# Every second pair's gathered rows are added by VectorE instead of by an identity product on TensorE

## The chip, the core and the metric

The kernel runs on one core of a Trainium2 chip. The metric is the device time in microseconds, from one launch to its end. Engines are named as the profile names them: PE is TensorE (PEld its weight loads), DVE is VectorE, ACT is ScalarE, POOL is GpSimd, SP is SyncE, which here only issues DMAs.

## The reference, cut to what matters

A graph of 6,250 nodes with 256 features and 100,000 edges, sorted by their target node `dst`. Three message rounds run over all edges; each takes, per target node, the maximum over its incoming edges.

```python
# round 0
e = relu((x[dst] - x[src]) @ theta_w.T + theta_b + x[src] @ phi_w.T + phi_b)
x = layernorm(x + segment_max(e, dst))
# rounds 1 and 2, he = 64 features per edge
hv = x @ W_in + b_in
for W, b in ((W_u0, b_u0), (W_u1, b_u1)):
    m = relu(concatenate([hv[src], he], -1) @ W + b)
    hv = where(has_in, segment_max(m, dst) + hv, hv)
x = layernorm(x + relu(hv @ W_ro + b_ro))
```

## The kernel before

**Layout of the edges.** The sorted edges are cut into 128 runs, one for each partition, of 782 edges each (`STEPS`). Step t handles edge t of all 128 partitions. Two steps are a *pair*, and a pair is also a *group* (`GS` = 2): 391 pairs in a round. Since a product with the node features does not depend on the target, it is computed once for each node before a round and stored in a table in HBM; a step then only gathers 128 table rows of 256 floats (1 KB each) by `src`.

**One pair in rounds 1 and 2.** (1) POOL issues two indirect DMAs (L590), one for each step, into a ring of `G` = 38 slots in SBUF (`gath`); a pair therefore reuses the slots of the pair 19 before it. (2) PE makes, in one PSUM bank, the product of the pair's 64 edge features with `W_u` (L867, 128x512) and adds the gathered rows by a product with the identity matrix (L869), for which it first waits for the rows (`wait_rows`). Both are fp32, and each shows as two MATMUL rows in the trace. The last one raises `group_summed`. There are six banks (`EDGE_BANKS`), so PE runs at most six pairs ahead of DVE. (3) DVE waits for `group_summed` and runs two states (L415), one for each step: `hist[s] = max(hist[s-1] + lift[t], edges)`, a running maximum that `lift` resets where a new target begins. The second state of a pair raises `state_done`, which frees the bank for PE. (4) After 8 steps, SP writes the 8 states to HBM (L529, 1 MB); the `hist` ring has room for three such chunks. ACT loads the edge features (L648) and handles one node tile every 16 steps (`back`, L762, L764 and L660).

**What sets the order.** Every engine has its own instruction queue and goes on when the semaphores that it waits for have the counts written in the program. POOL's wait ahead of a gather (L580) is for `group_summed` of the pair whose slots it reuses.

**Round 0** has the same frame, but its edges need no edge-feature product: from pair 25 on, one identity product (L846) a pair copies the gathered rows into a bank, out of three. After each round a phase with no edges follows, in which POOL gathers the maxima (L617) and PE, ACT and DVE make the next table.

Of the kernel before, what the change touches and what calls it, by code (L numbers as in the profile page):

```python
# [5 lines left out]
P = 128  # L6
NODES, EDGES, D, ED = 6250, 100000, 256, 64
# [4 lines left out]
STRIDE = TURNS * BODY  # L12
SLOTS = P * STEPS
GS = 2
GROUPS = STEPS // GS

G, H = 38, 24
# [6 lines left out]
NHE = 4  # L24
# [13 lines left out]
SPILL, SPILL_TILE = 12, 32  # L38
# [10 lines left out]
def gnn_kernel(nc, a):  # L49
# [10 lines left out]
    flat = lambda t: t.rearrange("p k f -> p (k f)")  # L60

    ctx = ExitStack()
    with ctx:
        def sb(name, shape, dt=f32):
            return ctx.enter_context(nc.sbuf_tensor(name, shape, dt))

        def sem(name):
            return ctx.enter_context(nc.semaphore(name))
# [5 lines left out]
        he_sb = sb("he_sb", [P, NHE, HC // 2 * P])  # L74
# [16 lines left out]
        w_e = [sb(f"w_e{r}", [P, 2 * D]) for r in range(2)]  # L91
# [4 lines left out]
        ident = sb("ident", [P, P])  # L96
# [59 lines left out]
        edge_bank = lambda r, t: edge_ps[:, t // 2 % EDGE_BANKS[r], :]  # L156
# [22 lines left out]
        group_summed = sem("group_summed")  # L179
        state_done = sem("state_done")  # L180
# [36 lines left out]
        def groups_to(s):  # L217
            return s // STRIDE * GROUPS + min(s % STRIDE // GS + 1, GROUPS)

        def real(t):  # L220
            return t < STEPS

        def in_spill(s):
            return G <= s < RAW

        def ring_place(s):
            return s if s < G else s - SPILL

        def pairs_in_slot(s):
            at = ring_place(s) // 2  # L230
            steps = [2 * q if 2 * q < G else 2 * q + SPILL for q in range(at % (G // 2), at + 1, G // 2)]
            return sum(real(step % STRIDE) for step in steps)

        def slot_filled(s):
            return gathered[ring_place(s) % G // 2]

        def edge_rows(s):
            if in_spill(s):
                return spill[:, s - G:s - G + 2, :]
            at = ring_place(s) % G  # L240
            return gath[:, at:at + 2, :]
# [49 lines left out]
        def _(dve):  # L291
            V = nc.vector
# [106 lines left out]
            def edge_maxima(r):  # L399
                for t in range(STEPS):  # L400
                    s = r * STRIDE + t
                    if s == 0:
                        for written, n in all_written(staged_written, 1):
                            dve.wait_ge(written, n)
                    if r == 0 and t == WEIGHTS_AT:
                        weights_and_biases()
                    if r == 0 and t % BODY == 0:
                        pick_rows(col_no[:, :])
                    if s % SC == 0 and s >= H:
                        dve.wait_ge(stored[s // SC % NS], 16 * stores(s // SC - NS))  # L410
                    if s % GS == 0:
                        dve.wait_ge(group_summed, groups_to(s))
                    V.drain()  # L413
                    edges = edge_bank(r, t)[:, t % 2 * D:(t % 2 + 1) * D]
                    state = V.scalar_tensor_tensor(hist[:, s % H, :], hist[:, (s - 1) % H, :], lift[:, t:t + 1], edges,  # L415
                                                   ALU.add, ALU.max)
                    if s % GS == GS - 1:
                        state.then_inc(state_done, 1)
                    if r == 0 and t % BODY == BODY // 2 - 1:
                        i = t // BODY  # L420
                        find_ends(i + 1, node_no[:, 0:1], end_row[:, i:i + 1], float(P))
                        if i == EARLY_TURNS:
                            bias_columns()
# [141 lines left out]
        def _(pool):  # L565
# [9 lines left out]
            def gather_edges(r):  # L575
                for t in range(STEPS):
                    s = r * STRIDE + t
                    if s % GS == 0 and s >= RAW:
                        before = ring_place(s) - G
                        pool.wait_ge(group_summed, groups_to(before if before < G else before + SPILL))  # L580
                    if s == RAW:
                        pool.wait_ge(edges_loaded, 16 * len(edge_loads))
                        for written, n in all_written(staged_written, 1):
                            pool.wait_ge(written, n)
                    if in_spill(s):
                        pool.indirect_dma_start(spill[:, s - G, :], None, a["x"],
                                                bass.IndirectOffsetOnAxis(src_sb[:, t:t + 1], 0)
                                                ).then_inc(spilled[(s - G) // 2], 16)
                    else:
                        pool.indirect_dma_start(gath[:, ring_place(s) % G, :], None, a["x"] if s < RAW else tables[r],  # L590
                                                bass.IndirectOffsetOnAxis(src_sb[:, t:t + 1], 0)
                                                ).then_inc(slot_filled(s), 16)
# [163 lines left out]
        def _(pe):  # L756
            T = nc.tensor
# [72 lines left out]
            def wait_rows(s):  # L830
                pe.wait_ge(slot_filled(s), 2 * 16 * pairs_in_slot(s))
# [24 lines left out]
            def messages(r):  # L856
                for g in range(GROUPS):
                    c = (r - 1) * HE_CHUNKS + g * GS // HC
                    if g * GS % HC == 0:
                        pe.wait_ge(he_loaded[c % NHE], 16 * (c // NHE + 1))  # L860
                    if g * GS >= 2 * EDGE_BANKS[r]:
                        pe.wait_ge(state_done, r * GROUPS + g - 2 * EDGE_BANKS[r] // GS + 1)
                    for t in range(g * GS, (g + 1) * GS, 2):
                        s = r * STRIDE + t
                        bank = edge_bank(r, t)
                        at = s % HC // 2 * P
                        T.matmul(bank, he_sb[:, c % NHE, at:at + P], w_e[r - 1][:, :], start=True, stop=False)  # L867
                        wait_rows(s)
                        last = T.matmul(bank, ident[:, :], flat(edge_rows(s)), start=False, stop=True)  # L869
                    last.then_inc(group_summed, 1)  # L870
                    if g % (BODY // GS) == BODY // GS // 4:
                        back(r * TILES + g // (BODY // GS))
# [19 lines left out]
            for r in range(ROUNDS):  # L892
# [9 lines left out]
                at = (r * STRIDE + STEPS - 1) % H  # L902
                for h in range(KH):
                    last = T.transpose(join_ps[0][:, h * P:(h + 1) * P], hist[:, at, h * P:(h + 1) * P], ident[:, :])
                last.then_inc(fix_turned, 1)
                pe.wait_ge(fix_scanned, KH * (r + 1))
                for h in range(KH):
                    last = T.transpose(join_ps[1][:, h * P:(h + 1) * P], fix_T[:, h, :], ident[:, :])
# [51 lines left out]
```

## Time and profile before

| | us |
|---|---|
| median of 3 runs | 3833.73 (3826.96 to 3835.83) |
| the profiled execution's own time | 3834.09 |
| its span, first to last instruction | 3832.3 |
| mean granted TensorE clock, as a share of 2.4 GHz | 0.832 |

The time of the profiled execution lies 0.4 us above the median, so its rows can be taken for the runs. A row of the profile gives a group of instructions with count, busy time and the idle time of the engine ahead of it, with what ended that idle time; "remote" stands where the profile found no instruction that ended it close before. The ends of matmuls are modelled in the profile, their starts are recorded.

### The profile page before, as it was taken

What the parts mean: (1) busy time and instruction counts of PE and PEld (TensorE: products, weight loads), DVE (VectorE), ACT (ScalarE), POOL (GpSimd) and SP (SyncE); (2) the same over time, 40 slices, a digit from 0 to 9 for tenths busy, and PEclk for the clock granted to TensorE, in tenths of its full rate; (3) what the DMA queues carried; (4) which work ended last, traced back from release to release, by engine and by line L of the source; (5) the groups of instructions that cost most, each with busy time, mean ns of one, the idle gap of its engine ahead of it and who ended that gap; (6) DMA issues with size and microseconds to landing.
All of it is one profiled execution on the core that took longest, in us unless ns stands there. A gap on an engine that the chain in (4) does not pass through costs nothing.

```text
span 3832.3 us, 24361 instructions
## 1 busy us (share of the span) xinstructions
PE 2670.1 (70%) x6466; PEld 1263.4 (33%) x6466; DVE 1455.2 (38%) x3424; ACT 200.4 (5%) x447; POOL 2377.7 (62%) x2508
## 2 busy tenths in 40 slices
PE   4866565556655767777777777775778877777776
PEld 3632222222222523333333333352333333333335
DVE  0454544454445513333333323321333333333336
ACT  1100000000001500000000000010000000000004
POOL 5456666666664466666666666456666666666644
PEclk7977777676777878889988888887898899999888
DMA  5545555555554656656666656565666666666554
GB/s 199 182 154 183 203 198 197 191 193 192 186 185 152 198 167 216 212 200 212 211 220 206 231 196 207 195 221 168 221 219 224 215 211 221 219 211 229 196 187 124
DMA packets 261239, 762.06 MB, mean 199 GB/s; under 512 B 54675, under 2 KB 107774, under 8 KB 224622
## 3 DMA queue, kind: packets, MB, share of 16 engines
q0 software_dynamic: 120048, 327.78, 28.7%
q1 hardware_dynamic: 87678, 353.79, 23.2%
q10 hardware_dynamic: 53376, 78.93, 6.7%
q8 instruction: 54, 0.88, 0.1%
q14 instruction: 83, 0.68, 0.1%
HBM read 413.88 MB, written 346.40 MB: 198 GB/s over the span
## 4 chain that ended last, share of the span: by engine, by line
PE 46%; another core or an unknown queue 23%; DVE 13%; issue 12%; DVEq 2%; DMA 2%; ACT 1%; POOL 0%; ACTq 0%; SPq 0%; POOLq 0%
PE edge_ps L869 15%; PE edge_ps L867 15%; DVE hist L415 11%; PE edge_ps L846 7%; PE edge_ps L762 4%; PE side_ps L762 2%; PE edge_ps L770 1%; DVE junk L346 1%; DVEq L345 1%; DVEq L413 1%; ACT x_sb L702 0%; DVE hist L450 0%; ACT gath L702 0%; PE side_ps L880 0%
## 5 line engine op out<-in xcount | busy, mean ns | idle before, releaser
L590 POOL DMA_INDIRECT gath<-table,src_sb x2296 | 2177.6, 948 | 1219.7 <-issue 625.4
L415 DVE SCALAR_TENSOR_TENSOR hist<-hist,lift,edge_ps 128x256 f32<-128x256 f32 x2346 | 1125.9, 480 | 2075.2 <-remote 1025.3
L867 PE MATMUL edge_ps<-w_e,he_sb 128*128 128x512 f32 x1564 | 930.9, 680 | 529.9 <-DVE hist L415 333.0
L869 PE MATMUL edge_ps<-gath,ident 128*128 128x512 f32 x1564 | 892.2, 653 | 29.2 <-issue 16.2
L846 PE MATMUL edge_ps<-gath,ident 128*128 128x512 f32 x732 | 495.2, 803 | 375.2 <-DVE hist L415 282.0
L867 PEld LDWEIGHTS edge_ps<-w_e,he_sb 128*128 128x128 f32 x1564 | 305.7, 212 | 1005.1 <-issue 678.5
L869 PEld LDWEIGHTS edge_ps<-gath,ident 128*128 128x128 f32 x1564 | 331.0, 212 | 466.6 <-issue 448.5
L846 PEld LDWEIGHTS edge_ps<-gath,ident 128*128 128x128 f32 x732 | 160.5, 244 | 642.1 <-DVE hist L415 412.0
L660 ACT COPY hv_sb<-side_ps 128x256 f32<-128x256 f32 x147 | 54.8, 373 | 3263.7 <-remote 2714.4
L617 POOL DMA_INDIRECT gath<-runs,end_row x147 | 144.4, 982 | 79.2 <-issue 42.6
L770 PE MATMUL edge_ps<-dst_f,onehot 128*128 128x512 f32 x200 | 91.6, 587 | 30.5 <-issue 17.2
L762 PE MATMUL edge_ps<-x_sb,hv_sb 128*128 128x256 f32 x196 | 51.4, 429 | 52.7 <-issue 25.6
L770 PEld LDWEIGHTS edge_ps<-dst_f,onehot 128*128 128x128 f32 x200 | 42.4, 225 | 103.6 <-issue 83.3
L762 PE MATMUL edge_ps<-w_ro,hist 128*128 128x256 f32 x196 | 54.8, 428 | 25.2 <-issue 13.4
L762 PE MATMUL edge_ps<-w_n,hist 128*128 128x256 f32 x196 | 53.1, 420 | 18.5 <-ACT hist L689 11.6
L599 POOL DMA_INDIRECT fix_rows<-runs,fix_from x3 | 2.8, 946 | 96.5 <-DMA runs<-hist 96.5
L762 PEld LDWEIGHTS edge_ps<-x_sb,hv_sb 128*128 128x128 f32 x196 | 42.3, 218 | 61.5 <-issue 26.7
L762 PE MATMUL edge_ps<-w_in_n,hist 128*128 128x256 f32 x196 | 53.9, 407 | 0.0
L762 PE MATMUL edge_ps<-x_sb,back_T 128*128 128x256 f32 x200 | 49.4, 392 | 6.4 <-issue 6.1
L346 DVE TENSOR_SCALAR_CACHE_REDUCE junk<-edge_ps,node_no 128x782 f32<-128x782 f32 x49 | 50.6, 1032 | 4.5
L762 PEld LDWEIGHTS edge_ps<-w_ro,hist 128*128 128x128 f32 x196 | 39.5, 213 | 35.4 <-ACT hist L689 15.4
L762 PE MATMUL side_ps<-w_in_n,back_T 128*128 128x256 f32 x196 | 50.5, 380 | 0.0
(136 smaller groups left out, 1157.1 us busy)
## 6 DMA issues: line engine op xcount, KB each, us to landing
runs<-hist SPq DMA_DIRECT2D x285, 1024.0 KB
he_sb<-in_he ACTq DMA_DIRECT2D x194, 256.0 KB
gath<-table,src_sb POOLq DMA_INDIRECT x2296
table<-hist SPq DMA_DIRECT2D x72, 256.0 KB
back_T<-x1T ACTq DMA_DIRECT2D x98, 128.0 KB
runs<-hist SPq DMA_DIRECT2D x33, 256.0 KB
x_sb<-in_x SPq DMA_DIRECT2D x49, 128.0 KB
back_T<-msgT ACTq DMA_DIRECT2D x49, 128.0 KB
```

Of the source, the lines that this page charges most:

```text
L345: V.drain()
L346: V.tensor_scalar(junk[:, :], query_ps[:, 0:STEPS], nodes, 0.0, ALU.is_lt, ALU.add, accum_out=counts[:, 1:2])
L413: V.drain()
L415: state = V.scalar_tensor_tensor(hist[:, s % H, :], hist[:, (s - 1) % H, :], lift[:, t:t + 1], edges, ALU.add, ALU.max)
L590: pool.indirect_dma_start(gath[:, ring_place(s) % G, :], None, a["x"] if s < RAW else tables[r], bass.IndirectOffsetOnAxis(src_sb[:, t:t + ...
L617: pool.indirect_dma_start(rows(u)[:, k, :], None, runs[0:SPARE, :], bass.IndirectOffsetOnAxis(end_row[:, lo + k:lo + k + 1], 0)).then_inc( ...
L660: A.copy(hv_sb[:, n % TILES, :], back_ps(n)).then_inc(back_kept, 1)
L762: last = T.matmul(to, left, right, start=(m == 0), stop=(bias is None and m == len(terms) - 1))
L770: last = T.matmul(query_ps[:, lo:hi], onehot[:, :], dst_f[:, lo:hi], start=True, stop=True)
L846: last = T.matmul(edge_bank(0, t), ident[:, :], flat(edge_rows(t)), start=True, stop=True)
L867: T.matmul(bank, he_sb[:, c % NHE, at:at + P], w_e[r - 1][:, :], start=True, stop=False)
L869: last = T.matmul(bank, ident[:, :], flat(edge_rows(s)), start=False, stop=True)
```

## The change

In rounds 1 and 2 every second pair (the odd ones, 195 in a round) no longer has its identity product. For such a pair PE makes the edge product alone and raises `group_summed` after it, without waiting for the rows. DVE waits for the rows and for `group_summed`, adds the bank to the rows in the gather ring in SBUF (one `tensor_tensor` of 128x512), and its two states then read that sum in SBUF instead of PSUM. The even pairs are done as before. Since DVE now reads slots of the ring, POOL's wait ahead of a gather, for all pairs and all three rounds, is now for `state_done` instead of `group_summed`.

```diff
+        def rows_on_vector(s):
+            return s >= STRIDE and s // 2 % 2 == 1
...
-                    if s % GS == 0:
+                    if t % 2 == 0 and rows_on_vector(s):
+                        dve.wait_ge(slot_filled(s), 2 * 16 * pairs_in_slot(s))
+                    if t % 2 == 0:
                         dve.wait_ge(group_summed, groups_to(s))
+                    if t % 2 == 0 and rows_on_vector(s):
+                        V.tensor_tensor(flat(edge_rows(s)), edge_bank(r, t), flat(edge_rows(s)), ALU.add)
                     V.drain()
-                    edges = edge_bank(r, t)[:, t % 2 * D:(t % 2 + 1) * D]
+                    if not rows_on_vector(s):
+                        edges = edge_bank(r, t)[:, t % 2 * D:(t % 2 + 1) * D]
+                    else:
+                        edges = edge_rows(s - t % 2)[:, t % 2, :]
                     state = V.scalar_tensor_tensor(hist[:, s % H, :], hist[:, (s - 1) % H, :], lift[:, t:t + 1], edges,
                                                    ALU.add, ALU.max)
...
-                        pool.wait_ge(group_summed, groups_to(before if before < G else before + SPILL))
+                        pool.wait_ge(state_done, groups_to(before if before < G else before + SPILL))
...
-                        T.matmul(bank, he_sb[:, c % NHE, at:at + P], w_e[r - 1][:, :], start=True, stop=False)
-                        wait_rows(s)
-                        last = T.matmul(bank, ident[:, :], flat(edge_rows(s)), start=False, stop=True)
+                        alone = rows_on_vector(s)
+                        last = T.matmul(bank, he_sb[:, c % NHE, at:at + P], w_e[r - 1][:, :], start=True, stop=alone)
+                        if not alone:
+                            wait_rows(s)
+                            last = T.matmul(bank, ident[:, :], flat(edge_rows(s)), start=False, stop=True)
```

## Rows read from the trace of the kernel before

**Rows 1.** The page: busy time by engine, and the chain's shares.

```profile
PE 2670.1 (70%) x6466; PEld 1263.4 (33%) x6466; DVE 1455.2 (38%) x3424; ACT 200.4 (5%) x447; POOL 2377.7 (62%) x2508
...
PE 46%; another core or an unknown queue 23%; DVE 13%; issue 12%; DVEq 2%; DMA 2%; ACT 1%; POOL 0%; ACTq 0%; SPq 0%; POOLq 0%
PE edge_ps L869 15%; PE edge_ps L867 15%; DVE hist L415 11%; PE edge_ps L846 7%; PE edge_ps L762 4%; PE side_ps L762 2%; PE edge_ps L770 1%; DVE junk L346 1%; DVEq L345 1%; DVEq L413 1%; ACT x_sb L702 0%; DVE hist L450 0%; ACT gath L702 0%; PE side_ps L880 0%
```

**Rows 2.** Rounds 0 to 2: us, then busy (count) of PE, PEld, DVE, ACT, POOL.

```profile
110.00:1215.00 1105.00, 676.92 (x1487) 298.54 (x1485) 549.86 (x1386) 32.45 (x72) 695.36 (x731) 0.76 0.55 187
1336.00:2469.00 1133.00, 844.83 (x1806) 359.62 (x1805) 375.02 (x782) 18.25 (x49) 734.32 (x776) 0.87 0.61 208
2574.00:3717.00 1143.00, 883.81 (x2004) 396.93 (x2002) 375.61 (x783) 18.26 (x49) 736.30 (x778) 0.88 0.62 211
```

**Rows 3.** Groups of instructions in round 1, the same window.

```profile
L590 POOL DMA_INDIRECT gath<-table,src_sb x776 | 734.9, 947 | 373.2 <-issue 207.9 <-remote 116.2 <-PE edge_ps L869 49.1
...
L869 PE MATMUL edge_ps<-gath,ident 128*128 128x512 f32 x781 | 444.0, 653 | 2.9 <-DMA gath<-table,src_sb 2.9
L415 DVE SCALAR_TENSOR_TENSOR hist<-hist,lift,edge_ps 128x256 f32<-128x256 f32 x782 | 375.3, 480 | 774.0 <-remote 363.7 <-PE edge_ps L869 273.5 <-issue 91.9
```

**Rows 4.** VectorE in order of time (start, us), at the start of round 1.

```profile
1375.11 1.03 DVE L415 SCALAR_TENSOR_TENSOR hist<-hist,lift,edge_ps 128x256 f32<-128x256 f32 x2 [9.80 <-remote]
...
1397.58 1.03 DVE L415 SCALAR_TENSOR_TENSOR hist<-hist,lift,edge_ps 128x256 f32<-128x256 f32 x2 [10.24 <-remote]
```

**Rows 5.** TensorE in the middle of round 1, around an idle stretch.

```profile
1893.76 1.02 PE L869 MATMUL edge_ps<-gath,ident 128*128 128x512 f32 x2
1900.63 2.04 PE L867 MATMUL edge_ps<-w_e,he_sb 128*128 128x512 f32 x2 [5.85 <-DVE hist L415]
```

**Rows 6.** VectorE in the same stretch and 25 us before it.

```profile
1869.41 8.92 DVE L415 SCALAR_TENSOR_TENSOR hist<-hist,lift,edge_ps 128x256 f32<-128x256 f32 x16 [4.66 <-remote]
...
1891.71 1.03 DVE L415 SCALAR_TENSOR_TENSOR hist<-hist,lift,edge_ps 128x256 f32<-128x256 f32 x2 [6.62 <-PE edge_ps L869]
1899.45 1.04 DVE L415 SCALAR_TENSOR_TENSOR hist<-hist,lift,edge_ps 128x256 f32<-128x256 f32 x2 [6.71 <-remote]
```

**Rows 7.** GpSimd in the same stretch.

```profile
1895.89 0.95 POOL L590 DMA_INDIRECT gath<-table,src_sb  x1 [0.30 <-issue]
1899.61 0.95 POOL L590 DMA_INDIRECT gath<-table,src_sb  x1 [2.78 <-remote]
```

**Rows 8.** End of round 1: the last gather, then TensorE and VectorE.

```profile
2442.24 0.95 POOL L590 DMA_INDIRECT gath<-table,src_sb  x1 [0.30 <-issue]
...
2455.86 1.02 PE L869 MATMUL edge_ps<-gath,ident 128*128 128x512 f32 x2
2456.72 1.02 PE L867 MATMUL edge_ps<-w_e,he_sb 128*128 128x512 f32 x2
...
2457.06 1.03 DVE L415 SCALAR_TENSOR_TENSOR hist<-hist,lift,edge_ps 128x256 f32<-128x256 f32 x2 [0.75 <-PE edge_ps L869]
```

**Rows 9.** GpSimd's waits for a slot: round 1, then round 2 (us in total, times, longest).

```profile
POOL gath L590 <- remote: 116.2, 57, 5.2
...
POOL gath L590 <- PE edge_ps L869: 49.1, 51, 3.5
...
POOL gath L590 <- remote: 117.3, 49, 5.5
...
POOL gath L590 <- PE edge_ps L869: 41.9, 34, 3.6
```

**Rows 10.** VectorE's nearest forms: duration min/median/max in ns, from bank, then from SBUF.

```profile
L473 DVE TENSOR_TENSOR hist<-edge_ps,hv_sb x25: 424/691/692, 2489.0 to 2564.8; 128x512 f32<-128x512 f32 x24, 128x256 f32<-128x256 f32 x1
...
L450 DVE SCALAR_TENSOR_TENSOR hist<-hist,x_sb x25: 426/693/694, 3737.3 to 3825.0; 128x512 f32<-128x512 f32 x24, 128x256 f32<-128x256 f32 x1
```

**Rows 11.** After round 0: gathers of maxima beside a VectorE operation with two SBUF inputs.

```profile
1245.03 0.66 DVE L466 TENSOR_TENSOR gath<-gath,hv_sb 128x512 f32<-128x512 f32 x1
...
1245.20 1.31 POOL L617 DMA_INDIRECT gath<-runs,end_row  x1 [0.30 <-issue]
```

## The prediction

> **What bounds the kernel now.** I read the page first. No engine is busy for more than 70% of the span, and the chain gives the largest named share, 15% each, to PE's two products of a pair, L867 and L869, but 23% to "another core or an unknown queue", on a kernel with one core [rows 1]. By the first reading PE is the bound and the change takes a quarter of its product work away; so the question is what the 23% is.
>
> Second, windows around the three rounds. Rounds 1 and 2 take 1133 and 1143 us for 391 pairs, 2.90 and 2.92 us a pair. Round 0 takes 1105 us, although PE makes one product a pair there and not two: 677 us of PE work against 845 and 884 [rows 2]. Halving PE's part is thus worth 28 to 38 us at most. Round 0 has other work of its own on DVE and only three banks, so this is a comparison and no proof, but a kernel bound by PE would show more.
>
> Third, what the engines wait for. In round 1 DVE is idle for 774 us, the largest part of it put down to "remote" [rows 3]. In the middle of the round PE's last product ends at 1893.76 + 1.02 = 1894.78 and PE then stands idle until DVE frees a bank [rows 5]. DVE stands idle until 1899.45 [rows 6]. From 1894.78 to 1899.45 neither does anything, and each waits for the other: the product that DVE waits for had ended at least 4.6 us before DVE was let go. At the start of the round, where POOL gathers without a pause, DVE gets one pair each 11.2 us, (1397.58 - 1375.11) / 2, with about 10 us idle before each [rows 4]. A wait for a store of `hist` could come only at every fourth pair, and these are neighbours. After the last gather of the round, at 2442.24, it is otherwise: a pair takes PE 1.72 us (0.86 from L869 to the next L867, twice), and DVE starts at 2457.06, 0.18 us after the product's modelled end, 2455.86 + 1.02 [rows 8].
>
> So while POOL issues gathers, the count that PE raises reaches the others late, and it gets through faster when POOL stops. Why, no row tells. What stops POOL is that count itself, through the 38-slot ring. POOL's own pace is 0.95 us a gather plus 0.30 [rows 3, 7], 782 x 1.25 = 978 us of a round. The rest is waiting: 57 + 51 waits in round 1 and 49 + 34 in round 2, 324.5 us in 191 waits [rows 9]. Less the 0.30 us that stands ahead of any gather, a wait costs 1.70 - 0.30 = 1.40 us, 267 us in all, and it comes once in 782 / 191 = 4.09 pairs. This loop of POOL and late counts bounds rounds 1 and 2.
>
> **The change, part by part.** *PE.* 195 x 2 identity products go, 780 MATMUL rows of the 653 ns group. By its busy time (444.0 us for 781 rows) that is 443 us of PE [rows 3]. It lies under the waiting for the late counts, of which there are as many as before. It shows only after the last gather of a round, where PE sets the pace: some 13 pairs at 1.72 us, afterwards by DVE at 1.36 us (below), 13 x 0.36 x 2 rounds = 9 us; I take -8. Bounds: 0, and -33 for both rounds together, half of the 28 and 38 us by which round 0 is shorter [rows 2].
>
> *DVE.* The nearest row to the added sum, bank plus SBUF to SBUF at 128x512, takes 0.69 us; a state of 128x256 with both tensors in SBUF takes 0.43 instead of 0.48 (the shortest of its group, the one that is 256 wide) [rows 3, 10]. A pair takes 1.03 us now, two states and 0.07 between them [rows 4]; an odd pair will take 0.69 + 0.07 + 0.43 + 0.07 + 0.43 = 1.69 us. That is 195 x 0.66 = 129 us more in each round, beside 774 us idle [rows 3]: no price as work. DVE's added wait for the rows costs nothing: POOL gathers up to 19 pairs ahead, over 50 us at 2.9 us a pair, and PE, which waits for the same rows earlier, lost 2.9 us in a round to them [rows 3]. Without that lead each odd pair would wait for a landing.
>
> *POOL's wait,* the edit that matters, and it counts for all pairs. Now POOL starts when the late count arrives: at 1899.61, 0.16 us after DVE started on the same count [rows 6, 7]. Afterwards it starts when DVE has ended the pair. DVE's count travels fast: PE starts at 1900.63, 0.14 us after DVE's end at 1899.45 + 1.04 [rows 5, 6]. A wait thus grows by the pair's time, 1.03 or 1.69, mean 1.36, + 0.14 - 0.16 = 1.34 us, from 1.40 to 2.74 us. Behind it POOL's next gathers are queued, and nothing else. If waits stay as frequent, that is 191 x 1.34 = +256 us. They won't: in a longer pause more late counts get through, so POOL can go further before the next. Call them e for each wait; the sum is 2.74 x 782 / (4.09 + e). The trace shows both ends. At 1899.45 one pair came and DVE was idle again; at 1869.41 sixteen states ran with no pause, so at least the five other banks' counts had come at once [rows 6]. e = 0 gives 523 us, +256; e = 5 gives 236, -31; e = 3.9 gives the 267 of today. I take e = 1.5, nearer to the single releases, of which I see more: 383 us, +116.
>
> *Gathers beside states in SBUF.* The states of odd pairs read two SBUF tensors, and the states of today one. Where DVE ran such an operation at a gather's start, until 1245.69, the gather took 1.31 us instead of 0.95 [rows 11]: it was held for 0.36 us, until the operation ended, from 0.13 us after its start. Over 2276 us [rows 2] 1564 gathers start, 0.69 in a us; 780 states of 0.43 us meet 0.69 x 0.43 x 780 = 231 of them, held for 0.215 us on average: 50 us. The 191 that start after a wait meet none, as the next operation is a sum or an even pair's state, so 44 us. Bounds: 0, and 100 if each is held for a whole state. The Trainium skill, SBUF — State Buffer, section "Who interferes with whom", infers that a two-input `tensor_tensor` does not hold up descriptor generation; by that this term would be 0, and the row above differs from it.
>
> The sum on the profile's own 3834.1 us, which is the median of the runs within 0.4: + 116 + 44 - 8 = 3986; I say **3985 us**.
>
> **Rivals.** *The longer pause lets nearly all late counts through* (the other side). For it: the burst of eight pairs at 1869.41 [rows 6]. Against it: the lone pair at 1899.45. With e = 6 the waits cost 2.74 x 782 / 10.09 = 212 us, -55; with the 44 and the -8 that is 3815, and 3771 if gathers aren't held. It decides from e = 5.2 on, or 3.7 without held gathers.
>
> *PE is the bound after all,* as the chain has it. Half of L869's 15% of 3832 us is 287 us: 3547. This holds if the ends of products in the profile are far too early. Against it are round 0 and the 0.18 us at the round's end [rows 2, 8], where the same model of the ends is in use. The Trainium skill, Perfetto Trace Analysis, section "Tensor Engine Instruction (MATMUL, LD_WEIGHTS)", says that the end of a matmul is estimated and not observed, which is what this rival would need.
>
> *The delay of POOL is hidden.* For it: rows lie in SBUF tens of us before their use. Against it: POOL's 978 us fill 86% of a round, so a lost us is hardly made up. It gives 3834, no change.
>
> **How the numbers follow.** Two runs of this kernel can be told apart by about 0.2%, 8 us. Forecast (slower): 0.66, its own range 3860 to 4110 (e from 3 down to 0 with the held gathers at 44 give 3905 to 4126; without held gathers 44 less). Pause lets counts through (faster): 0.15. PE the bound (faster): 0.08. Hidden: 0.11. So faster 0.23, within 0.2% 0.11, slower 0.66. The range 3800 to 4110 leaves out the PE case, the lower half of the pause case, and the far end of the forecast, some 0.2; the bounds of all terms reach from 3770 to 4190.
>
> **What would show it.** L869's rows fall from 1564 to 784 and PE's busy time by about 440 us, while the rounds do not get shorter. POOL's waits are put down to DVE's L415, with 2 to 3 us each and fewer than 191 of them in rounds 1 and 2. Gathers in rounds 1 and 2 get a mean of about 0.975 us instead of 0.947. DVE still shows long "remote" waits behind products that had ended. I am wrong if the waits of POOL become so much rarer that their sum falls, or if DVE's idle time before a pair shrinks with PE's work.

## The result and the profile after

The changed kernel takes 3878.16 us (median of 7 runs, 3870.04 to 3888.23) against 3833.65 us: 1.0124 times the kernel before, interval 1.0108 to 1.0139, 45 us slower. Set against the kernel before once more on another chip it was 1.0105 (1.0081 to 1.0129). Forecast were 3985 us, 151 us slower: the sign is right, the size is more than three times too large. The profiled execution took 3882.11 us, with a span of 3880.3 us.

The page of the changed kernel: busy time by engine, the chain's shares, and the groups of the products, the sums and the states.

```profile
PE 2439.2 (63%) x5686; PEld 1142.1 (29%) x5686; DVE 1709.5 (44%) x3814; ACT 200.0 (5%) x447; POOL 2387.7 (62%) x2508
...
PE 38%; another core or an unknown queue 23%; DVE 17%; issue 14%; DVEq 4%; DMA 1%; ACT 1%; POOL 1%; ACTq 0%; SPq 0%; POOLq 0%
...
L878 PE MATMUL edge_ps<-w_e,he_sb 128*128 128x512 f32 x1564 | 949.1, 721 | 807.1 <-DVE hist L425 424.6
...
L419 DVE TENSOR_TENSOR gath<-edge_ps,gath 128x512 f32<-128x512 f32 x390 | 267.6, 686 | 548.5 <-remote 265.0
L881 PE MATMUL edge_ps<-gath,ident 128*128 128x512 f32 x784 | 491.8, 715 | 16.5 <-DMA gath<-table,src_sb 15.8
L425 DVE SCALAR_TENSOR_TENSOR hist<-hist,lift,gath 128x256 f32<-128x256 f32 x780 | 379.3, 486 | 61.0 <-issue 3.4
```

The change is there as described: 784 rows of the second product instead of 1564, 390 sums of 0.69 us, 780 states from SBUF. PE's busy time fell by 231 us and not by the 440 forecast, for the rows that are left take longer: 715 ns, where those of round 1 had a mean of 653 [rows 3]. In the chain PE's share fell from 46% to 38% and VectorE's rose from 13% to 17% [rows 1]; the 23% without a name stayed.

The three rounds after (columns as in [rows 2], then the granted clock, DMA share and GB/s):

```profile
110.00:1248.00 1138.00, 700.81 (x1485) 307.99 (x1483) 549.52 (x1386) 32.14 (x72) 694.26 (x732) 0.73 0.54 182
1369.00:2508.00 1139.00, 716.79 (x1418) 290.48 (x1416) 502.23 (x977) 18.25 (x49) 740.11 (x775) 0.77 0.62 206
2612.00:3763.00 1151.00, 753.75 (x1614) 334.25 (x1612) 502.65 (x977) 18.25 (x49) 741.39 (x778) 0.79 0.63 210
```

Against [rows 2] round 0, whose work the change doesn't touch, is 33 us longer, rounds 1 and 2 only 6 and 8 us. In rounds 1 and 2 PE has 15% less busy time and VectorE a third more, while the rounds change by under 1%. PE, now idle for longer between products, was granted a mean clock of 0.77 and 0.79 of 2.4 GHz there, where it had 0.87 and 0.88; with it went half of the busy time that the rows removed had taken.

POOL's gathers after, as a group, from the first to the last state of rounds 0, 1 and 2:

```profile
L600 POOL DMA_INDIRECT gath<-table,src_sb x732 | 694.3, 948 | 456.7 <-issue 229.9 <-DVE hist L425 226.7
...
L600 POOL DMA_INDIRECT gath<-table,src_sb x775 | 740.1, 955 | 374.5 <-issue 258.3 <-DVE hist L425 116.3
...
L600 POOL DMA_INDIRECT gath<-table,src_sb x777 | 741.0, 954 | 382.6 <-issue 241.8 <-DVE hist L425 140.8
```

And POOL's waits for a slot in the same stretches (us in total, times, longest):

```profile
POOL gath L600 <- DVE hist L425: 226.7, 96, 45.1
...
POOL gath L600 <- DVE hist L425: 116.3, 47, 8.4
...
POOL gath L600 <- DVE hist L425: 140.8, 55, 9.8
```

All named waits are put down to VectorE now, 102 in rounds 1 and 2 where there were 191 [rows 9]. These labels are a poor count of POOL's stops. In the trace before, only 137 gathers of these two rounds have more than 0.40 us of idle time ahead of them, 276 us beyond the 0.30 us that stand ahead of every gather, so some of the 191 waits cost nothing; after, 120 gathers have it, 285 us, and 47 of them are labelled "issue". The number to follow is therefore POOL's whole idle time less 0.30 us a gather; I call it the round's *pauses*. Round 1: 374.5 - 775 x 0.30 = 142 us, before 373.2 - 776 x 0.30 = 140 us [rows 3]. Fewer stops, and nearly the same pauses. Round 0's 237 us contain the first wait of 45.1 us, which was there before too, 42.2 us long, but ended ahead of the first state; without it the pauses of round 0 grew from 159 to 192 us, as much as the round. The other kernels with the moved wait in round 0 have such a first wait, of 41 to 47 us, in their pauses of round 0 too.

### The profile page after: what moved, and what is told of

Read it like the earlier page. It is cut to its first block, busy times and chain, and to the rows that moved or that the text cites. A ratio compares the mean times of both kernels' runs of the same rounds, so it can differ in the third digit from the quotient of the medians.

```text
span 3880.3 us, 23581 instructions
## 1 busy us (share of the span) xinstructions
PE 2439.2 (63%) x5686; PEld 1142.1 (29%) x5686; DVE 1709.5 (44%) x3814; ACT 200.0 (5%) x447; POOL 2387.7 (62%) x2508
## 4 chain that ended last, share of the span: by engine, by line
PE 38%; another core or an unknown queue 23%; DVE 17%; issue 14%; DVEq 4%; DMA 1%; ACT 1%; POOL 1%; ACTq 0%; SPq 0%; POOLq 0%
PE edge_ps L878 15%; DVE hist L425 12%; PE edge_ps L881 7%; PE edge_ps L856 6%; PE edge_ps L772 4%; DVEq L420 3%; PE side_ps L772 2%; DVE gath L419 2%; PE edge_ps L780 1%; DVE junk L349 1%; DVEq L348 1%; POOL gath L600 1%; ACT x_sb L712 0%; PE side_ps L892 0%
## 5 line engine op out<-in xcount | busy, mean ns | idle before, releaser
L878 PE MATMUL edge_ps<-w_e,he_sb 128*128 128x512 f32 x1564 | 949.1, 721 | 807.1 <-DVE hist L425 424.6
L425 DVE SCALAR_TENSOR_TENSOR hist<-hist,lift,edge_ps 128x256 f32<-128x256 f32 x1566 | 751.6, 480 | 1258.5 <-remote 751.3
L856 PE MATMUL edge_ps<-gath,ident 128*128 128x512 f32 x732 | 501.7, 811 | 341.7 <-DVE hist L425 237.3
L419 DVE TENSOR_TENSOR gath<-edge_ps,gath 128x512 f32<-128x512 f32 x390 | 267.6, 686 | 548.5 <-remote 265.0
L881 PE MATMUL edge_ps<-gath,ident 128*128 128x512 f32 x784 | 491.8, 715 | 16.5 <-DMA gath<-table,src_sb 15.8
L425 DVE SCALAR_TENSOR_TENSOR hist<-hist,lift,gath 128x256 f32<-128x256 f32 x780 | 379.3, 486 | 61.0 <-issue 3.4
L856 PEld LDWEIGHTS edge_ps<-gath,ident 128*128 128x128 f32 x732 | 161.8, 246 | 606.7 <-DVE hist L425 362.2
L881 PEld LDWEIGHTS edge_ps<-gath,ident 128*128 128x128 f32 x784 | 180.8, 232 | 269.5 <-issue 246.1
L780 PE MATMUL edge_ps<-dst_f,onehot 128*128 128x512 f32 x200 | 106.3, 667 | 67.0 <-issue 39.0
L772 PE MATMUL side_ps<-w_in_ro,back_T 128*128 128x256 f32 x196 | 59.2, 431 | 0.0
L772 PEld LDWEIGHTS side_ps<-w_in_ro,back_T 128*128 128x128 f32 x196 | 44.9, 229 | 37.1 <-issue 33.1
```

The lines of the kernel that those rows point to most:

```text
L419: V.tensor_tensor(flat(edge_rows(s)), edge_bank(r, t), flat(edge_rows(s)), ALU.add)
L772: last = T.matmul(to, left, right, start=(m == 0), stop=(bias is None and m == len(terms) - 1))
L780: last = T.matmul(query_ps[:, lo:hi], onehot[:, :], dst_f[:, lo:hi], start=True, stop=True)
L856: last = T.matmul(edge_bank(0, t), ident[:, :], flat(edge_rows(t)), start=True, stop=True)
L878: last = T.matmul(bank, he_sb[:, c % NHE, at:at + P], w_e[r - 1][:, :], start=True, stop=alone)
```

## The experiments

Rounds run from the start of the first state to the end of the last; the two kernels that were traced twice (before and changed) differ by 1 to 6 us in a round, once by 16. Kernels of one group of runs shared a chip (the kernel before has medians from 3811 to 3836 us on these chips), so times are compared as ratios.

| kernel | ratio to before (interval) | rounds 0, 1, 2, us | pauses, us |
|---|---|---|---|
| before, shown first | 1 | 1104, 1132, 1141 | 159, 140, 142 |
| before, again | 1 | 1108, 1133, 1135 | 161, 141, 140 |
| changed | 1.0124 (1.0108 to 1.0139) | 1138, 1138, 1150 | 237, 142, 150 |
| changed, again | 1.0105 (1.0081 to 1.0129) | 1122, 1144, 1153 | 226, 146, 154 |
| wait moved | 1.0115 (1.0098 to 1.0132) | 1121, 1136, 1142 | 225, 142, 147 |
| product dropped | 0.9953 (0.9936 to 0.9969) | 1099, 1119, 1121 | 154, 130, 132 |
| sum added | 1.0165 (1.0145 to 1.0185) | 1129, 1150, 1158 | 224, 153, 160 |
| split wait | 1.0134 (1.0117 to 1.0151) | 1101, 1152, 1152 | 153, 159, 153 |
| sum in bank | 1.0127 (1.0106 to 1.0148) | 1134, 1134, 1152 | 232, 145, 158 |
| three banks | 1.0055 (1.0038 to 1.0072) | 1110, 1141, 1151 | 162, 142, 147 |
| three banks, wait moved | 1.0260 (1.0237 to 1.0282) | 1126, 1153, 1190 | 220, 155, 186 |
| count by two | 1.0007 (0.9998 to 1.0017) | 1105, 1126, 1134 | 157, 140, 141 |
| 30 slots | 0.9905 (0.9885 to 0.9925) | 1102, 1124, 1132 | 154, 140, 142 |
| 24 slots | 0.9888 (0.9861 to 0.9914) | 1105, 1117, 1128 | 151, 136, 139 |
| half rows | 1.0000 (0.9989 to 1.0011) | 1104, 1138, 1143 | 157, 143, 145 |
| small stores | 0.9998 (0.9988 to 1.0009) | 1107, 1137, 1140 | 161, 144, 145 |
| half gathers | 0.7988 (0.7972 to 0.8004) | 1104, 725, 771 | 159, 214, 254 |
| three quarters | 0.8509 (0.8487 to 0.8531) | 1108, 845, 852 | 161, 103, 106 |

### The edits one by one

The moved wait, alone:

```
-                        pool.wait_ge(group_summed, groups_to(...))
+                        pool.wait_ge(state_done, groups_to(...))
```

> The kernel before with one edit of the change: POOL waits for the states of a slot's pair (all rounds) and not for its products. Theory 1 (pauses): rounds 1 and 2 need a certain sum of POOL's pauses for the late counts, so later starts make the pauses fewer, and the move costs there about what the change cost in all, 6 and 8 us; round 0 gets its 34 us: about 3834 + 48 = 3882 us. Theory 2 (two effects that cancel): the move costs what was predicted, 58 us a round, and the dropped products pay it back: about 3834 + 34 + 116 = 3984 us. Theory 3 (the move is free, the loss of round 0 is something else): 3834 us.

Measured 1.0115, 44 us of 3834: near theory 1 by the total, and theory 2 falls. The same chip's round 0 with the old wait is in the two runs "product dropped" and "split wait", 1099 and 1101 us; it is 1121 us here. So some 22 us of the 44 lie in round 0, where the prediction had put nothing, and by difference the other 22 in rounds 1 and 2 (the kernel before has no trace on this chip). Over all traces round 0 takes 1099 to 1110 us with the old wait and 1121 to 1138 with the moved one. POOL's waits in rounds 1 and 2 of this kernel:

```profile
POOL gath L590 <- DVE hist L415: 137.2, 52, 6.0
...
POOL gath L590 <- DVE hist L415: 131.5, 52, 6.6
```

104 waits, 268.7 us; less 0.30 each a wait costs 2.28 us (1.40 before) and comes once in 782 / 104 = 7.5 pairs (4.09 before). By the gathers with more than 0.40 us ahead of them, whatever the label, it is 2.61 us once in 7.2 pairs against 2.01 once in 5.7; their sum is 282 us against 276. By either count the stops are longer and rarer, and the pauses as a whole stay. How that goes is seen in two of them, with VectorE's work, in order of time:

```profile
1909.91 8.95 DVE L415 SCALAR_TENSOR_TENSOR hist<-hist,lift,edge_ps 128x256 f32<-128x256 f32 x16 [6.72 <-remote]
...
1911.21 0.95 POOL L590 DMA_INDIRECT gath<-table,src_sb  x1 [4.77 <-DVE hist L415]
...
1947.27 8.97 DVE L415 SCALAR_TENSOR_TENSOR hist<-hist,lift,edge_ps 128x256 f32<-128x256 f32 x16 [7.43 <-remote]
...
1948.57 0.95 POOL L590 DMA_INDIRECT gath<-table,src_sb  x1 [5.11 <-DVE hist L415]
```

POOL starts 1.30 us after VectorE, where the forecast had 1.03 + 0.14 for an even pair. But VectorE then runs eight pairs without a pause, and POOL goes 26 gathers, 13 pairs, to its next stop ((1948.57 - 5.11 - 1911.21) / 1.25).

The second product dropped, nothing in its place:

```
-                        T.matmul(bank, he_sb[...], w_e[r - 1][:, :], start=True, stop=False)
+                        alone = rows_on_vector(s)
                         wait_rows(s)
+                        last = T.matmul(bank, he_sb[...], w_e[r - 1][:, :], start=True, stop=alone)
-                        last = T.matmul(bank, ident[:, :], flat(edge_rows(s)), start=False, stop=True)
+                        if not alone:
+                            last = T.matmul(bank, ident[:, :], flat(edge_rows(s)), start=False, stop=True)
```

> The kernel before with the second product of every odd pair of rounds 1 and 2 left out and nothing in its place (the rows of these pairs are gathered and waited for, but enter no sum). Theory 1 (pauses): PE isn't what the rounds wait for; only the 13 pairs behind the last gather gain, some 8 us: 3820 to 3834 us. Theory 2 (two effects that cancel): the 443 us less PE work gives back about 50 us a round: about 3730 us. If PE were the bound with its real pace, 287 us less: 3547 us.

Measured 0.9953, -18 us: a little more than theory 1 allows, far from theory 2's 100 us. (PE waits for the rows ahead of both products here, one product earlier than before.) A quarter of the product work of rounds 1 and 2 gives back half a per cent; PE isn't the bound. The pauses of both rounds fell by 10 us each, so PE's work isn't without influence on them.

The sums and the moved wait, with PE's products kept (`messages` as in the kernel before):

> The changed kernel with TensorE's products all kept (the rows of odd pairs are thus added twice, once by each engine): the moved wait and VectorE's sums without the dropped products. Theory 1 (pauses): as the changed kernel, plus the 8 us behind the last gathers: 3878 to 3895 us. Theory 2 (two effects that cancel): 3834 + 34 + 116 + held gathers 11 = about 3990 us.

Measured 1.0165. Less the moved wait's 1.15% the sums cost 0.50%, 19 us, with some 10 us of uncertainty, as each ratio is known to about 0.2%. The three edits add up to 1.15 + 0.50 - 0.47 = 1.18%, where the whole change measured 1.24 and 1.05: no interaction shows. Changed and unchanged kernel side by side on one chip:

> The kernel before, unchanged, for a trace on the same chip as the runs beside it. Its median on two chips was 3834 and 3811 us: between these, with rounds 0, 1, 2 in the same proportion as in the trace shown, 1104, 1132 and 1141 us from the first state to the last.

> The changed kernel, unchanged, for a trace and a ratio on the same chip as the runs beside it: 1.0124 times the kernel before. By the single edits (moved wait +43 us, dropped products -18, VectorE's sums and their held gathers +20) the sum is +45 us. If round 0 alone carries the loss, its stretch is longer by 34 us and rounds 1 and 2 by under 10 each; if the moved wait also costs there, round 0 by 22 to 30 and the others by 7 to 12 each.

Rounds 0 to 2 are longer by 14, 11 and 18 us here, where the two traces on different chips gave 34, 6 and 8. The loss isn't round 0's alone: its share is a third here and 70% there, half in the mean.

The wait split by what the slot's last pair was:

```
+                        pool.wait_ge(state_done if rows_on_vector(freed) else group_summed, groups_to(freed))
```

> The changed kernel, but POOL waits for the states only where the slot's last pair was one that VectorE summed; for the pairs of round 0 and the even pairs of rounds 1 and 2 it waits for the products, as before. Theory 1 (pauses): round 0 gets its 34 us back and rounds 1 and 2 change little: 3878 - 34 = about 3844 us. Theory 2 (two effects that cancel): half of the waits of rounds 1 and 2 get cheaper too while the products stay dropped: about 3844 - 50 = 3794 us. If the loss of round 0 doesn't come from the wait: 3878 us.

Measured 1.0134: no theory gave this. Round 0 is back (1101 us, pauses 153 us), but the whole is no shorter than the changed kernel's 1.0124, for rounds 1 and 2 take 1152 us each and lose again what round 0 gained. Why a mixed wait makes their pauses 153 to 159 us is not settled.

The sum written back to PSUM, so that no state reads two tensors in SBUF:

```
-                        V.tensor_tensor(flat(edge_rows(s)), edge_bank(r, t), flat(edge_rows(s)), ALU.add)
+                        V.tensor_tensor(edge_bank(r, t), edge_bank(r, t), flat(edge_rows(s)), ALU.add)
```

> The changed kernel, but VectorE's sum goes back into the bank in PSUM, and all states read a bank, so no VectorE operation of rounds 1 and 2 has two tensors in SBUF. Theory 1 (held gathers): gathers of rounds 1 and 2 fall from 0.955 back to 0.947 us on average, 774 x 0.008 x 2 = 12 us, and of the 19 us by which the sums on VectorE were dearer, these 12 go: about 3866 us where the changed kernel takes 3878. Rival (the sums cost by the time they add ahead of the states' count): as the changed kernel, 3878 us, with the gathers at 0.947 us all the same.

Its gathers in round 1:

```profile
L597 POOL DMA_INDIRECT gath<-table,src_sb x775 | 734.6, 948 | 377.3 <-issue 255.7 <-DVE hist L422 121.6
```

The gathers are back at 948 ns, and the ratio is 1.0127, the changed kernel's: the rival holds. The 5 us a round that the gathers no longer take stand in the pauses, 145 and 158 us.

### Why round 0 lost more than rounds 1 and 2

Round 0 uses three banks, rounds 1 and 2 six. `EDGE_BANKS = (3, 3, 3)`, with the old wait and with the moved one:

> The kernel before with three banks for the edge products in rounds 1 and 2 instead of six, as in round 0. The control of the run beside it. At most three counts can be outstanding; if a pause lets through what is outstanding, up to six at once, rounds 1 and 2 get more pauses and lose some 20 to 60 us each: 3870 to 3950 us. If only single counts matter, 3834 us.

> Three banks in all rounds, and POOL's wait moved to the states as in the change. Theory 1 (with three banks a longer pause can't let more than three counts through, so the later start isn't earned back): against the three-bank kernel, each of rounds 1 and 2 loses what round 0 loses, 14 to 34 us, so about 60 to 80 us in all. Rival (round 0 loses for its own VectorE work, the search for the runs' ends): rounds 1 and 2 lose under 10 us each, 20 to 45 us in all with round 0.

Three banks alone cost 0.55%, 21 us: more than nothing, less than the 20 to 60 us a round of the forecast. With three banks in all rounds the moved wait costs 2.60 - 0.55 = 2.05%, 79 us, against 44 us with six. Rounds 1 and 2 lose 12 and 39 us by it. The gathers of round 2, with the old wait and with the moved one:

```profile
L590 POOL DMA_INDIRECT gath<-table,src_sb x777 | 736.6, 948 | 380.3 <-issue 207.4 <-remote 154.6 <-PE edge_ps L869 18.3
...
L590 POOL DMA_INDIRECT gath<-table,src_sb x777 | 736.5, 948 | 419.0 <-issue 236.4 <-DVE hist L415 182.6
```

The total of 79 us is theory 1's; its 14 to 34 us for each round was missed on either side, by 12 and by 39. So the moved wait costs more where there are fewer banks. Why is not shown: theory 1's picture, that POOL's lead ends sooner with three banks, isn't what round 2 shows. There the stops (more than 0.40 us ahead of a gather) were 49 before the move and 48 after it, 8 pairs apart, but grew from 2.93 to 3.80 us. In round 1 they did become rarer, 67 where there had been 86. With six banks the move made stops rarer in both rounds and the sum stayed. Round 0's own work on VectorE isn't needed to explain its loss; that it has no part in it isn't shown.

### What fixes the pauses

Half of the gathers left out in rounds 1 and 2:

```
+                    if rows_on_vector(s):
+                        continue
```

> The kernel before without the gathers of the odd pairs in rounds 1 and 2 (TensorE adds what the slots held before in their place). Theory 1 (POOL's gathers and the late counts bound the rounds): POOL's part falls from 978 to 489 us, and PE is next with its 845 to 884 us of work: rounds of about 900 us in place of 1132 and 1141, about 3834 - 470 = 3360 us, with PE busy nearly throughout. Theory of PE's real pace (counts are late because the products really end late, whatever POOL does): rounds as before, 3834 us.

Measured 0.7988, some 300 us less than theory 1's 3360. POOL, PE and VectorE in the middle of round 1, in order of time:

```profile
1500.01 0.94 POOL L595 DMA_INDIRECT gath<-table,src_sb  x1 [1.24 <-PE edge_ps L875]
1500.17 1.02 PE L875 MATMUL edge_ps<-gath,ident 128*128 128x512 f32 x2
...
1501.30 1.04 DVE L418 SCALAR_TENSOR_TENSOR hist<-hist,lift,edge_ps 128x256 f32<-128x256 f32 x2 [0.68 <-PE edge_ps L875]
```

And the whole of round 1 by engines (columns as above):

```profile
1336.00:2062.00 726.00, 719.49 (x1807) 334.79 (x1805) 375.70 (x783) 18.23 (x49) 362.74 (x385) 1.00 0.74 253
```

PE is busy for 719 of 726 us at a granted clock of 1.00, and VectorE starts 0.11 us after the modelled end of the product, 1500.17 + 1.02. The rounds, 725 and 771 us, are PE's; theory 1 had put them at 900, with PE's busy time as it was at a clock of 0.87 and 0.88. So this count is prompt when POOL gathers half as much, and PE's real pace is far from 1133 us. Theory 1 holds in kind, and the rival "PE is the bound" is dead.

Half as many counts, each worth two pairs:

```
+                    if g % 2 == 1:
+                        last.then_inc(group_summed, 2)
```

> The kernel before, but in rounds 1 and 2 PE raises its count by two behind every second pair (and by one behind the last), so that half as many counts have to get through; products, gathers, states and all waits are the same. Theory 1 (what the rounds wait for is counts getting through while POOL gathers, most pauses letting one through): with each count worth two pairs fewer pauses are needed; between a third and all of the 137 + 138 us of pauses that rounds 1 and 2 showed in POOL beyond its own pace go: 3560 to 3740 us. Rival (a count that reaches the others one pair later only adds delay; what is held back is time, not a number of counts): same or slower, 3834 to 3900 us.

No change, 1.0007. In round 1 POOL waits less often and longer, for the same sum; its waits there:

```profile
POOL gath L590 <- remote: 141.1, 45, 6.9
...
POOL gath L590 <- PE edge_ps L869: 8.5, 5, 3.8
```

50 waits instead of 108 [rows 9] (stops of over 0.40 us: 46 instead of 74), pauses of 140 us. My picture, a certain number of counts that each need an opening, is wrong.

A shorter ring (`G, H = 30, 24`), narrower gathers, smaller stores and other work on POOL:

> The kernel before with 30 slots for gathered rows instead of 38, 15 pairs instead of 19. Theory 1 (the sum of POOL's pauses is set by what gets the counts through, not by how far POOL runs ahead): the same sum, 3834 to 3860 us. Rival (a loop of fixed length: 19 pairs at 2.9 us are 55 us from a gather to the reuse of its slot): 15 pairs in 55 us, 3.7 us a pair, some 300 us more in each round, 4700 us.

> The kernel before with gathers of rounds 1 and 2 that fetch 512 bytes for each partition instead of 1 KB (half rows, of other nodes; the other half of each slot keeps what it held), as many gathers and rows as before. Theory 1 with the number of gathers as cause: rounds 1 and 2 as before, 3834 us. Rival (the bytes of the gathers, or the DMA engines' time for them, are what holds the counts and paces the round): the pauses shrink by half or more, 3834 - 137 to - 275 = 3560 to 3700 us.

> The kernel before with the stores of the states in rounds 1 and 2 cut to one step of each chunk (seven of eight rows are left out), with all their semaphores. Theory 1 (POOL's gathers alone hold the counts): as before, 3834 us, at most 20 us less. Rival (the stores' traffic on the DMA engines, a megabyte for every fourth pair, holds rows or counts back): rounds 1 and 2 shorter by a good part of their 275 us of pauses, under 3750 us.

```
+                        nc.gpsimd.drain()
+                        nc.gpsimd.iota(junk[:, 0:P], ...)
```

> The kernel before with one more POOL operation behind each pair's two gathers in rounds 1 and 2, no DMA: a drain and a 128x128 iota, some 0.25 to 0.5 us each pair, so 98 to 195 us of POOL's time a round. Theory 1 (what the counts need is a sum of time in which POOL issues no gathers): the filler is such time too, POOL's waits for slots fall by about as much, and the rounds are longer by at most 30 us each, in all 3834 to 3895 us. Rival (POOL's own work plus the same waits): longer by 98 to 195 us in each round, 4030 to 4220 us.

> The kernel before with one small POOL operation more behind each pair's two gathers in rounds 1 and 2: a 128x1 iota into a column of its own, and no drain ahead of it. Its 0.13 us alone are 51 us a round, with an issue of 0.1 to 0.3 us ahead of it 90 to 170 us. Theory 1 (the rounds need some 137 us in which POOL issues no gathers, whatever it does then): POOL's pauses beyond its own pace shrink by the filler's time and the rounds stay within 20 us: 3834 to 3875 us. Rival (what counts is that POOL stands still): the filler comes on top, 51 to 170 us a round: 3935 to 4170 us.

Fewer slots, half of the gathers' bytes, and an eighth of the stores' bytes all leave the pauses of rounds 1 and 2 at 140 to 145 us: neither the lead, nor the gathers' bytes, nor the stores alone fix them. The 30 slots made the kernel 36 us shorter, which neither theory gave; where that lies is seen with 24 slots below. The two fillers tell nothing on the question, and neither forecast of the first holds. It ran into 1923.6 us of idle time ahead of its 782 operations, 2.46 us each, which I put down to the drain, as the second filler has none of it; it took 1.4998 times the time:

```profile
2512.27 0.96 POOL L590 DMA_INDIRECT gath<-table,src_sb  x1 [0.30 <-issue]
2515.21 0.24 POOL L595 IOTA junk<- 128x128 f32 x1 [1.99 <-issue]
```

The second, 1.0003, lay wholly within the 0.30 us ahead of the next gather (the gather behind it has 0.16 us of idle time left), so it took nothing from the pauses; its theory 1 gave the time, but was not put to the test.

The last pair asked whether the pauses go with the gathers or with the pairs: a quarter of the gathers out, and all second products with them (`if left_out(s): continue` in the gathers, the first product alone in `messages`); beside it `G, H = 24, 24`.

> The kernel before with the gathers of every fourth pair left out in rounds 1 and 2 and all second products of these rounds left out (PE multiplies by the edges' weights alone), so that PE has about half of its work and POOL 586 gathers instead of 782. If the pauses go with the gathers (each gather is in the end worth 1.44 us: 0.95 + 0.30 and 0.18 of pause, (733 + 242 + 137) / 774): 843 us and a tail of 20 us a round, about 3280 us. If they go with the pairs (137 us a round as before): 587 x 1.25 + 137 + 20 = 890 us a round, about 3335 us. If they vanish as in the run with half of the gathers, where PE had all its work: 755 us a round, about 3070 us.

> The kernel before with 24 slots for gathered rows, 12 pairs, after 30 slots had given 0.9905 of its time, with the pauses' sums unchanged in rounds 1 and 2 (135 and 138 us) and most of the gain around the rounds. Theory 1 (the pauses' sum doesn't depend on the ring; a shorter ring starts round 0 earlier and has fewer rows to fill): the gain goes on, 0.98 to 0.99, 3755 to 3800 us. Rival (a loop of fixed length, which 15 pairs still covered): 12 pairs no longer cover it and the pauses grow: 3850 us or more.

Gathers of rounds 1 and 2 with three quarters:

```profile
L595 POOL DMA_INDIRECT gath<-table,src_sb x581 | 549.1, 945 | 277.5 <-issue 161.8 <-remote 74.8 <-PE edge_ps L874 40.9
...
L595 POOL DMA_INDIRECT gath<-table,src_sb x583 | 551.0, 945 | 280.6 <-issue 160.9 <-remote 69.3 <-PE edge_ps L874 50.4
```

Measured 0.8509, near the 3280 us of "the pauses go with the gathers". The pauses are 277.5 - 581 x 0.30 = 103 and 106 us, 0.18 us a gather, as with all gathers (140 / 776); a round is 1.455 us a gather (845.4 / 581), before 1132.3 / 775 = 1.461. With half of PE's work, three quarters of the rows and as many pairs as before, that is the one thing that stays: in these rounds a gather comes to 1.46 us in the end, 0.95 visible, 0.30 to the next, 0.18 as pauses that the ring hands back to POOL, and the rest the round's end behind the last gather. But the run left out half of PE's work with the gathers, and a quarter of it alone had taken 10 us off each round's pauses; how much of the fall from 140 to 103 us belongs to the gathers isn't separated. What stands behind the 0.18 us no run shows; it stays open.

24 slots give the fastest of the kernels here that leave nothing out, 0.9888, 43 us less than before. In its own trace 13 us of that lie ahead of the first state (93.3 us after the start, 106.7 on the same chip before), and 23 us in rounds 1 and 2. VectorE at the start of round 1 with 24 slots:

```profile
1319.22 1.05 DVE L415 SCALAR_TENSOR_TENSOR hist<-hist,lift,edge_ps 128x256 f32<-128x256 f32 x2 [16.44 <-PE edge_ps L869]
...
1357.15 1.04 DVE L415 SCALAR_TENSOR_TENSOR hist<-hist,lift,edge_ps 128x256 f32<-128x256 f32 x2 [9.80 <-issue]
1363.46 2.16 DVE L415 SCALAR_TENSOR_TENSOR hist<-hist,lift,edge_ps 128x256 f32<-128x256 f32 x4 [5.27 <-PE edge_ps L869]
```

The stretch with one pair each 11 us ends 44 us after the round's first state, 1363.46 - 1319.22; before, a lone pair still comes at 1397.58 [rows 4], 61 us after the first state at 1337.0. A shorter ring makes POOL stop sooner, and the counts come sooner.

## Why the prediction was wrong

*What bounds the kernel* stands: not PE but POOL and the late counts (half gathers, product dropped).

*POOL's wait* is the step that failed, "I take e = 1.5, nearer to the single releases, of which I see more: 383 us, +116": a delay of 1.34 us at each wait was to raise the waits' sum by 116 us. The sum didn't rise. By the labels that the forecast used, a wait grew by 2.28 - 1.40 = 0.88 us, e was 7.5 - 4.09 = 3.4, and the sum was 104 x 2.28 = 237 us, less than the 267 of before; in the changed kernel it was 227, and such a fall was the forecast's own sign of being wrong. By all stops over 0.40 us, labelled or not, stops came 1.5 pairs further apart, which is the forecast's e, but each grew by 0.60 us only, and the sum was 282 us against 276. So the 191 waits of 1.40 us were a misreading to begin with: 137 stops of 2.01 us stood behind them. I had treated the stops as a cost with a frequency of their own, but moving the wait left their sum where it was, and why it stays is open. In rounds 1 and 2 the moved wait cost some 20 us instead of 116.

*Round 0* was left out of that sum, although the text said that the wait counts for all pairs. It lost about 22 us, the other half of the moved wait's 44 us; with its three banks a moved wait costs more than with six, as the run with three banks in all rounds shows.

*Gathers beside states in SBUF*: 44 us were taken, and the gathers grew by 6.1 + 5.1 = 11 us (0.955 us where 0.975 was forecast), on the other chip by 16. The effect is there. In rounds 1 and 2 of the changed kernel 91 gathers take over 1.00 us, and each of them starts during states that read two tensors in SBUF; before the change, and with the sum in the bank, no gather of these rounds takes that long. One of the longest:

```profile
1715.81 1.04 DVE L425 SCALAR_TENSOR_TENSOR hist<-hist,lift,gath 128x256 f32<-128x256 f32 x2
...
1715.92 1.19 POOL L600 DMA_INDIRECT gath<-table,src_sb  x1 [0.30 <-issue]
```

It was held for about 0.24 us, where the row of the forecast had 0.36 [rows 11]; the term was three to four times too large. The Trainium skill, SBUF — State Buffer, section "Who interferes with whom", infers that a two-input `tensor_tensor` doesn't hold up descriptor generation. The states here are `scalar_tensor_tensor` operations with two such inputs, and the trace shows gathers held beside them, as [rows 11] shows one held beside a `tensor_tensor`. The 11 us don't show in the time: with the sum in the bank the ratio was 1.0127 against 1.0124, and the pauses were longer.

*VectorE's sums* were "no price as work", and cost 19 us by the ratios, held gathers included, of the 254 us that they add (1709.5 - 1455.2). Idle time (774 us in round 1) hid nearly all, not all. A state with both tensors in SBUF took 0.486 us and not the 0.43 of the forecast, no less than one from a bank.

*PE's products* were worth -18 us, taken at -8 with bounds of 0 and -33. Behind the last gather of round 1 the changed kernel runs at VectorE's pace:

```profile
2481.90 0.68 DVE L419 TENSOR_TENSOR gath<-edge_ps,gath 128x512 f32<-128x512 f32 x1
...
2484.74 0.68 DVE L419 TENSOR_TENSOR gath<-edge_ps,gath 128x512 f32<-128x512 f32 x1
```

2.84 us for two pairs, 1.42 each, where 1.36 was worked out and PE took 1.72 before.

So the sum was 116 + 44 - 8 = 152 and is, by the single edits, 44 for the moved wait, half of it in round 0, 19 for the sums with their held gathers, and -18 for the products: 45.

*The rivals*: PE as the bound is refuted, and the delay isn't hidden as a whole. "The longer pause lets nearly all late counts through" was half right: a longer stop was followed by a longer lead, so that the stops' sum stayed; it did not fall far enough to make the kernel faster.

## What to carry to other kernels

A stall whose sum stays put when its single waits are moved, merged or shortened is not a price for each wait: before multiplying an added delay by a number of waits, ask what else would set the length of the stage if the delay were nil, and test it by leaving out a known share of the suspect and nothing else. Count the stops by the idle time itself, not by the label of what ended it. Where a wait is moved later, look at the buffers behind it: with six banks most of the delay was earned back, with three less of it. And apply a changed wait to every stage that executes it, also those whose work the change leaves alone.

## What the runs showed of the hardware

A POOL operation with a drain ahead of it, behind two gathers, had 2.46 us of idle time before it on average, longer than the two gathers' own 1.9 us, and made the kernel half as long again; a small POOL operation without it fitted into the 0.30 us between gathers at no cost (1.0003). Gathers of 512 bytes a row took 946 ns, those of 1 KB 947 [rows 3], and the whole kernel took the same time (1.0000); with half as many gathers a round fell from 1132 to 725 us. A gather that started during a state with two tensors in SBUF took up to 1.2 us where others took 0.95. PE's granted clock was 1.00 where it was busy nearly throughout (half gathers), 0.87 to 0.88 before and 0.77 to 0.79 with a quarter of its products gone, where its busy time fell by 231 us, half of the 443 us that the rows removed had taken.
